# A transformer-style layer on eight cores: the output weights and a scratch tensor laid out row by row, stores given to another engine's queue, and a first piece of the second weight product moved between transposes

## The edit

`Wo` is laid out on the host so that each load of 256 columns reads one contiguous row of 4,096 values per partition, where it had read 16 pieces of 256 values. `S1sc` is kept as whole rows of a tile, so that a row load reads 2,048 contiguous values per partition, where it had read four pieces of 512. The first two of the four parts of `b1` are loaded once block 14 of the first product is done, the other two just ahead of the row parts that they go with. The stores of the `Wo` results are issued by SyncE, behind the row loads of a tile, no longer by ScalarE behind each eviction; the evictions stand one behind each gelu instead of two behind every other, and the first row steps between the gates are spread otherwise. In the second product the groups of pieces 0 and 1 with tiles 0 to 5 run between the transposes of tile 7, in other PSUM banks (`bank2`); and the last phase, which takes the pieces tile by tile, covers pieces 62 and 63 where it had covered 60 to 63.

```diff
@@ -32,7 +32,7 @@
     Wx_hbm = dram("Wx", [128, 16 * 320], F32)
     Wg_hbm = dram("Wg", [16, 128, 2048], F32)
     bgc_hbm = dram("bgc", [128, 16], F32)
-    Wo_hbm = dram("Wo", [D, D], F32)
+    Wo_hbm = dram("Wo", [8, 128, 16 * 256], F32)
     At_hbm = dram("At", [N, H], F32)
     Dpc_hbm = dram("Dpc", [128, 16], F32)
     w1_hbm = dram("w1blk", [64, 128, 2048], F32)
@@ -44,7 +44,7 @@
     bsel_hbm = dram("bsel", [64, H * 128], BF16)
     eyeb_hbm = dram("eyeb", [128, 128], BF16)
     out_hbm = dram("out", [TOWN, D], F32, "ExternalOutput")
-    S1_hbm = dram("S1sc", [8, 16, 128, 512], F32, "Internal")
+    S1_hbm = dram("S1sc", [8, 128, INNER], F32, "Internal")
     S2_hbm = dram("S2sc", [24, 128, 512], F32, "Internal")
     s_hbm = dram("ssc", [32, 128, 512], F32, "Internal")
     sg_hbm = dram("sgsc", [16, 128, 2048], BF16, "Internal")
@@ -110,8 +110,8 @@
 
 
 
-    ROW_DVE = [0] + [2 * c for c in range(1, 16)]
-    ROW_ACT = [0, 1, 3, 6, 8, 8, 10, 14, 18, 20, 22, 24, 24, 28, 32, 36]
+    ROW_DVE = [0, 1, 2, 4, 7, 10] + [2 * c for c in range(6, 16)]
+    ROW_ACT = [0, 1, 2, 3, 6, 8, 10, 14, 18, 20, 22, 24, 24, 28, 32, 36]
 
     TURN_MID = {7: (0, 0), 8: (0, 2), 14: (1, 1), 15: (1, 3)}
     TURN_END = {7: (0, 1), 8: (0, 3), 13: (1, 0), 14: (1, 2)}
@@ -125,10 +125,15 @@
         return {(2, 0): 5, (2, 2): 6, (3, 0): 14, (3, 2): 15, (4, 0): 23, (4, 2): 24}.get((t, j))
 
 
-    WO_GELU = {(3, 1): (5, 6), (3, 3): (7, 8), (4, 1): (14, 15), (4, 3): (16, 17), (5, 1): (23, 24), (5, 3): (25, 26)}
+    WO_GELU = {(3, 0): (5,), (3, 1): (6,), (3, 2): (7,), (3, 3): (8,), (4, 0): (14,), (4, 1): (15,), (4, 2): (16,),
+               (4, 3): (17,), (5, 0): (23,), (5, 1): (24,), (5, 2): (25,), (5, 3): (26,)}
     WO_SQUARE = {2: (0, 1), 3: (9, 10), 4: (18, 19), 5: (27, 28, 29, 30, 31)}
     WO_TURN = {(2, 3): (2, 3), (2, 7): (4,), (3, 1): (11,), (3, 3): (12,), (3, 7): (13,), (4, 1): (20,), (4, 3): (21,),
                (4, 7): (22,)}
+
+    def wo_stores(t):
+
+        return {2: range(0, 2), 3: range(2, 11), 4: range(11, 20), 5: range(20, 32)}.get(t, range(0))
 
 
     ORDER1 = [(q, True, False) for q in range(16)]
@@ -155,7 +160,7 @@
     KEPT2 = [sum(q >= 48 for q in ORDER2[:i + 1]) for i in range(64)]
 
     def f2_tile_end(db, t):
-        return 8 * (16 * db + 15) + t + 1 if db < 3 else 8 * 60 + 4 * (t + 1)
+        return 8 * (16 * db + 15) + t + 1 if db < 3 else 8 * 62 + 2 * (t + 1)
 
     with ExitStack() as ctx:
         base = nc.sbuf_base
@@ -308,6 +313,10 @@
         def wg_ready(c):
             return wg_in[c % 3], 16 * (c // 3 + 1)
 
+        def bank2(t):
+
+            return bank((0, 1, 2, 3, 6, 7, 4, 5)[t])
+
         def gate_banks(c):
             return pm[:, 3072:4096] if c % 2 else pm[:, 0:1024]
 
@@ -368,6 +377,12 @@
                         e.wait_ge(resum1, RESUMS1[i - 3])
                 e.dma_start(out=w1f[i % 3][:], in_=w1_hbm[q]).then_inc(w1_in[i % 3], 16)
 
+            def b1_load(c):
+                e.dma_start(out=b1B[:, c * 2048:(c + 1) * 2048], in_=b1B_hbm[:, c * 2048:(c + 1) * 2048]).then_inc(row_in[c], 16)
+
+            e.wait_ge(f1_done, BLOCK_END[14])
+            b1_load(0)
+            b1_load(1)
             e.wait_ge(f1_done, 128)
             for i in range(4):
                 e.wait_ge(s1_out[i], 16 * 32)
@@ -376,13 +391,19 @@
             e.wait_ge(resum1, 16)
             for t in range(8):
                 for c in range(4):
-                    if t == 0:
-                        e.dma_start(out=b1B[:, c * 2048:(c + 1) * 2048],
-                                    in_=b1B_hbm[:, c * 2048:(c + 1) * 2048]).then_inc(row_in[c], 16)
-                    else:
+                    if t == 0 and c >= 2:
+                        b1_load(c)
+                    if t >= 1:
                         e.wait_ge(q2_done, 8 * (t - 1) + 2 * c + 2)
-                    e.dma_start(out=row[:, c * 2048:(c + 1) * 2048].rearrange("p (b i) -> p b i", b=4),
-                                in_=S1_hbm[t, 4 * c:4 * c + 4].rearrange("b p i -> p b i")).then_inc(row_in[c], 16)
+                    e.dma_start(out=row[:, c * 2048:(c + 1) * 2048],
+                                in_=S1_hbm[t][:, c * 2048:(c + 1) * 2048]).then_inc(row_in[c], 16)
+                for u in wo_stores(t):
+
+                    p, t2 = u // 4, 2 * (u % 4)
+                    e.wait_ge(sev_done, u + 1)
+                    e.dma_start(out=s_hbm[8 * (p // 2) + t2:8 * (p // 2) + t2 + 2, :, 256 * (p % 2):256 * (p % 2) + 256
+                                          ].rearrange("t p c -> p t c"),
+                                in_=sev[u % 3].rearrange("p (t c) -> p t c", t=2)).then_inc(s_out[u % 3], 16)
 
             e.wait_ge(z_done, 32)
             def b2_load(db):
@@ -469,7 +490,7 @@
             def store1(n):
                 ib, t = GROUPS[n]
                 e.wait_ge((ev1_dve, ev1_act)[n % 2], n // 2 + 1)
-                e.dma_start(out=S1_hbm[t, ib], in_=ev1[n % 4][:]).then_inc(s1_out[n % 4], 16)
+                e.dma_start(out=S1_hbm[t][:, ib * 512:(ib + 1) * 512], in_=ev1[n % 4][:]).then_inc(s1_out[n % 4], 16)
 
             def evict1(n):
 
@@ -587,12 +608,6 @@
                 if u >= 3:
                     e.wait_ge(s_out[u % 3], 16 * (u // 3))
                 e.activation(out=sev[u % 3][:], in_=wo_bank(u), func=AF.Copy).then_inc(sev_done, 1)
-                e.wait_ge(sev_done, u + 1)
-
-                p, t = u // 4, 2 * (u % 4)
-                e.dma_start(out=s_hbm[8 * (p // 2) + t:8 * (p // 2) + t + 2, :, 256 * (p % 2):256 * (p % 2) + 256
-                                      ].rearrange("t p c -> p t c"),
-                            in_=sev[u % 3].rearrange("p (t c) -> p t c", t=2)).then_inc(s_out[u % 3], 16)
 
             def gelu(t, c):
                 rc = row[:, c * 2048:(c + 1) * 2048]
@@ -684,7 +699,7 @@
                     if q < 4:
                         e.wait_ge(q2_done, 64)
                     else:
-                        e.wait_ge(f2_done, 8 * (q - 3))
+                        e.wait_ge(f2_done, max(16, 8 * (q - 3)))
                     e.activation(out=sg2[q % 4][:], in_=w2f[i % 3][:], func=AF.Sign).then_inc(sgn2, 1)
                     if q % 3 == 2:
                         keep_signs((q - 2) // 3)
@@ -696,7 +711,7 @@
                     else:
                         for i in range(2):
                             e.wait_ge(s_out[i], 16 * 11)
-                    e.activation(out=zb8[v % 8][:], in_=bank(t), func=AF.Copy).then_inc(ev2_act, 1)
+                    e.activation(out=zb8[v % 8][:], in_=bank2(t), func=AF.Copy).then_inc(ev2_act, 1)
             for v in range(32):
                 e.wait_ge(fz_done, v + 1)
                 e.activation(out=z_place(v)[:], in_=z_place(v)[:], func=AF.Silu).then_inc(si_done, 1)
@@ -962,7 +977,7 @@
                     else:
                         for i in range(2):
                             e.wait_ge(s_out[i], 16 * 11)
-                    e.tensor_copy(zb8[v % 8][:], bank(t)).then_inc(ev2_dve, 1)
+                    e.tensor_copy(zb8[v % 8][:], bank2(t)).then_inc(ev2_dve, 1)
             e.wait_ge(al2_in, 16)
             e.reduce_sum(out=alphas[:, 3:4], in_=al2B[:], axis=AX.X).then_inc(al2_v, 1)
             e.wait_ge(al2_v, 2)
@@ -992,7 +1007,7 @@
                 else:
                     e.wait_ge(f2_done, f2_tile_end(3, t))
                     e.wait_ge(o_out[z_turn(v) % 6], 16 * (z_turn(v) // 6))
-                    acc = bank(t)
+                    acc = bank2(t)
                 e.scalar_tensor_tensor(out=z_place(v)[:], in0=acc, scalar=a1col[:, 16 + t:17 + t],
                                        in1=b2B[db % 2][:], op0=ALU.mult, op1=ALU.add).then_inc(fz_done, 1)
                 if v >= 1:
@@ -1170,41 +1185,52 @@
                                      wo_place(p)[:, k * 256:(k + 1) * 256], start=(k == 0), stop=(k == 15))
                 m.then_inc(wo_done, 1)
 
+
+            def group2(q, t):
+                db, g = q // 16, q % 16
+                if q == 0 and t == 0:
+                    e.wait_ge(sev_done, 32)
+                if q == 0:
+                    e.wait_ge(tev_done, 8 * (t + 1) if t < 6 else 64)
+                elif g == 0:
+                    e.wait_ge((ev2_dve, ev2_act)[t % 2], 4 * (db - 1) + t // 2 + 1)
+                for c in range(4):
+                    ic = 4 * g + c
+                    m = e.matmul(bank2(t), k2T[t][:, ic * 128:(ic + 1) * 128], sg2[q % 4][:, c * 512:(c + 1) * 512],
+                                 start=(ic == 0), stop=(ic == 63))
+                m.then_inc(f2_done, 1)
+
             for t in range(2, 8):
                 for u in wo_ahead(t):
                     wo_group(u)
                 for j in range(4):
                     turn_rows(t, j)
+                    if t == 7:
+
+                        if j % 2 == 0:
+                            e.wait_ge(sgn2, j // 2 + 1)
+                        for t2 in range(3 * (j % 2), 3 * (j % 2) + 3):
```

(31 more changed lines are left out.)

## The program it belongs to

```python
xn = layernorm(x)                                     # x: [4, 2048, 2048]
# recurrent half
p = xn @ Wx                                           # B, C, delta
gate = sigmoid(xn @ Wg + bg)
hs = scan(exp(delta * A) * h + delta * delta)         # over time
y = (einsum("blhn,bln->blh", hs, C)[..., None] + xg * Dp).reshape(...) * gate
s = y @ Wo                                            # Wo: [2048, 2048]
# feed-forward half, both products with quantized rows and signs of weights
h = bit_linear(xn, w1, b1, 2048)                      # w1: [8192, 2048]
h = gelu(h)
g = silu(bit_linear(h, w2, b2, 8192))                 # w2: [2048, 8192]
x = x + s * g

def bit_linear(x, w, b, dim):
    x = x / sqrt(mean(x * x) + 1e-6) * dim ** -0.5
    scale = 127 / max(abs(x))                         # per row
    q = clip(round(x * scale), -128, 127) / scale
    return q @ (sign(w) * mean(abs(w))).T + b
```

## Baseline

| what | us |
|---|---|
| time, median of 3 runs (lowest to highest) | 1529.72 (1527.73 to 1532.51) |
| the profiled execution's own time | 1525.64 |
| its span, slowest core | 1524.1 |
| spans of the eight cores | 1504.7 to 1524.1 |
| TensorE matmul busy | 1345.9 (88%) |
| VectorE busy | 997.5 (65%) |
| ScalarE busy | 854.8 (56%) |
| chain that ended last: TensorE, issue, DMA, VectorE, ScalarE | 59%, 12%, 11%, 8%, 7% |

### Its profile

The page is one execution under the profiler, slowest core; times in us unless marked ns, Lnnn a source line. Parts: engine busy times, 40 slices in busy tenths (PEclk is TensorE's granted clock), DMA queues, the critical chain, the costliest instruction groups (busy, mean ns, idle before and its releaser), DMA issues.

```text
span 1524.1 us, 20107 instructions; the slowest of 8 cores (1504.7 to 1524.1 us)
## 1 busy us (share of the span) xinstructions
PE 1345.9 (88%) x6978; PEld 649.4 (43%) x6978; DVE 997.5 (65%) x886; ACT 854.8 (56%) x746; POOL 69.6 (5%) x104
## 2 busy tenths in 40 slices
PE   2799998999999999998899986724999999999967
PEld 1344444443333333333445875612444444444433
DVE  6862457349999999963888774587544444432446
ACT  4652456249999989954577665888434334331111
POOL 1100001000000000001000001000001001000000
PEclk9999999999999999999899998855999999999989
DMA  9967658435566555549857598544868667649998
GB/s 299 328 226 196 224 201 273 135 111 192 196 206 202 198 189 189 189 111 259 146 130 170 174 228 186 156 143 154 311 214 274 248 224 294 229 164 193 282 258 275
DMA packets 110323, 319.21 MB, mean 209 GB/s; under 512 B 9600, under 2 KB 34176, under 8 KB 89040
## 3 DMA queue, kind: packets, MB, share of 16 engines
q1 hardware_dynamic: 55344, 222.32, 45.6%
q0 software_dynamic: 24640, 45.16, 14.0%
q10 hardware_dynamic: 30240, 50.46, 8.9%
HBM read 273.07 MB, written 62.92 MB: 220 GB/s over the span
## 4 chain that ended last, share of the span: by engine, by line
PE 59%; issue 12%; DMA 11%; DVE 8%; ACT 7%; ACTq 1%; SPq 1%; DVEq 0%; POOL 0%; POOLq 0%
PE pm L1190 29%; PE pm L1019 12%; PE pm L1103 5%; DVE d L820 4%; PE pm L1088 3%; PE pm L1169 3%; DMA row<-S1sc 3%; DMA WoB<-Wo 2%; PE pm L1066 2%; DMA w1f<-w1blk 2%; DMA S1sc<-ev 2%; PE pm L1127 1%; DVE d L828 1%; DVE ev L720 1%; PE pm L1078 1%
## 5 line engine op out<-in xcount | busy, mean ns | idle before, releaser
L1019 PE MATMUL pm<-sl,k1T 128*128 128x512 bf16 x2048 | 465.5, 384 | 19.3 <-ACT k1T L513 19.3
L1190 PE MATMUL pm<-sg,k2T 128*128 128x512 bf16 x2048 | 446.4, 381 | 14.0 <-DMA sg<-sgsc 12.6
L1019 PEld LDWEIGHTS pm<-sl,k1T 128*128 128x128 bf16 x2048 | 195.4, 99 | 286.6 <-issue 70.9
L1190 PEld LDWEIGHTS pm<-sg,k2T 128*128 128x128 bf16 x2048 | 201.1, 98 | 259.1 <-issue 20.4
L951 DVE TENSOR_REDUCE aw<-w2f 128x1 f32<-128x2048 f32 x64 | 145.7, 2284 | 141.4 <-DMA w2f<-w2blk 141.2
L688 ACT ACTIVATE sg<-w2f 128x2048 bf16<-128x2048 f32 x46 | 87.8, 1910 | 178.6 <-PE pm L1190 169.9
L1169 PE MATMUL pm<-WoB,yfB 128*128 128x256 bf16 x1024 | 118.7, 279 | 14.3 <-DMA WoB<-Wo 11.2
L460 ACT ACTIVATE sl<-w1f 128x2048 bf16<-128x2048 f32 x64 | 121.6, 1900 | 17.2 <-DMA w1f<-w1blk 9.4
L1103 PE MATMUL pm<-xnT_ow,WgB 128*128 128x512 bf16 x512 | 117.7, 388 | 1.2 <-DVE yfB L934 1.2
L1169 PEld LDWEIGHTS pm<-WoB,yfB 128*128 128x128 bf16 x1024 | 102.1, 100 | 29.3 <-issue 15.2
L713 DVE TENSOR_REDUCE aw<-w1f 128x1 f32<-128x2048 f32 x48 | 108.7, 2265 | 0.1
(11 more groups left out here) (111 smaller groups left out, 1265.2 us busy)
## 6 DMA issues: line engine op xcount, KB each, us to landing
w1f<-w1blk SPq DMA_DIRECT2D x80, 1024.0 KB, 5.5
w2f<-w2blk SPq DMA_DIRECT2D x64, 1024.0 KB, 6.7
S1sc<-ev ACTq DMA_DIRECT2D x128, 256.0 KB, 3.6
row<-S1sc SPq DMA_DIRECT2D x32, 1024.0 KB, 8.4
xt<-x_sh POOLq DMA_DIRECT2D x8, 1024.0 KB, 7.4
WgB<-Wg POOLq DMA_DIRECT2D x16, 512.0 KB, 7.0
WoB<-Wo POOLq DMA_DIRECT2D x8, 1024.0 KB, 17.8
ssc<-sev ACTq DMA_DIRECT2D x32, 256.0 KB, 3.8
```

What stands on the lines that cost most here:

```text
L1019: m = e.matmul(bank(n % 4), k1T[:, k * TOWN + t * 128:k * TOWN + (t + 1) * 128], sl_of(ib)[:, k * 512:(k + 1) * 512], start=(k == 0), stop ...
L1190: m = e.matmul(bank(t), k2T[t][:, ic * 128:(ic + 1) * 128], sg2[q % 4][:, c * 512:(c + 1) * 512], start=(ic == 0), stop=(ic == 63))
```

## A guess before measuring

Limits were TensorE between the gates, a chain of VectorE, ScalarE and row loads in the row work, and the closing's own transfers. Gains of 11 + 17 + 5 + 2 = 35 us take 1529.7 to about 1495 us, range 1483 to 1512.

## Measured

Faster: a run takes 1.0% less time than it did.

The changed kernel takes 1515.93 us (median of four runs, 1512.57 to 1516.39) where the kernel before took 1531.12 us beside it (1527.73 to 1533.01): a ratio of 0.9895, 95% interval 0.9872 to 0.9917. That is 15 us faster, where 35 were forecast. The profiled execution took 1515.85 us; its slowest core is core 6.

A forecast was written before the change was run, and what follows sets the result against it.

The forecast's parts named there:

- 17 us in the row work: Row work: contiguous Wo 9 us, stores 7 less 4 given back, shorter row waits 5, together 17 us saved.
- Wo, 9 us: Row work: contiguous Wo should end nearly all of TensorE's 11.2 us wait for Wo, saving 9 us.
- Stores, 3 us net: Row work: evictions freed of issuing stores save 7 us; 4 given back as SyncE's stores stand behind four row loads.
- strongest way to a slower kernel: Tiles 3 to 5: evictions wait some 10 us each for stores, closing absorbs gates' gain; about 1536 us, slower 0.03.
- Row waits, 5 us: Row work, tiles 3 to 7: shorter waits for rows save 5 us.
- Gates, 11 us: Between the gates: row parts come in time, ending TensorE's 9.1 us halt; with the slow clock that follows, 11 us saved.
- Early groups of the second product, 5 us: Between tile 7's first transpose and the second product: early groups fit into TensorE's 6 us free, saving 5 us.
- The end, 2 us: Last phase: the 12.63 us wait for signs goes, but the closing is held by its own transfers; 2 us come through.

## Afterwards

### Why the prediction was wrong

The direction was right, the size was not: 35 us were forecast, 15 measured, and the time lies above the range.

**Main cause.** In tiles 4 and 5 of the row work, row loads, loads of Wo and stores fly at the same time over the same transfer engines, and what one of them gained another lost: the two tiles took 92.2 us before and 93.7 after. TensorE's wait for Wo, 3 to 11 us a core, fell to nothing, as forecast; but in the row work VectorE went on waiting for rows (20.0 us on the mean core before, 18.0 after), and ScalarE's evictions began to wait for stores (1.2 us before, 21.5 after). With the three Wo loads of this time cut to a sixteenth the two tiles took 78.8 us, VectorE waited 6.9 us for rows and ScalarE 7.4 for stores, and the kernel was 0.9% (14 us) faster than the changed one: its time is 0.9802 of the kernel before, the changed kernel's 0.9895.

While these loads fly the transfer engines have little to spare. In the changed kernel's slowest core they were busy 0.89 of the time from 876 to 905 us and 0.93 from 918 to 950; over the whole of the two tiles it was 0.68 and 0.70 on the mean core, since they rest between (0.18 from 905 to 918 us). The trace of before showed the same: 0.72 and 0.74 over tiles 4 and 5, and on its slowest core, from 924 to 950 us (from:to, length, busy time of PE, PEld, DVE, ACT and POOL with instructions, clock, share of the transfer engines, GB/s),

```profile
924.00:950.00 26.00, 13.59 (x124) 10.94 (x125) 13.41 (x13) 9.79 (x10) 2.33 (x2) 0.74 1.05 226
```

a share of 1.05 (a packet counts in the window in which it begins, so that the share can pass 1).

**The step that failed: 17 us in the row work.** The forecast added 9 us for Wo, 7 for the stores less 4 given back, and 5 for shorter row waits, each from its own row of the profile, as if these transfers did not touch each other. The row work from the first Wo group to tile 7's rounding shrank by 3.1 us. The runs give it step by step: 216.7 us before; 218.4 with both layouts and the stores as before and everything else changed; 228.9 with whole rows added; 218.3 with contiguous Wo added to that; 213.6 with the stores given to SyncE, which is the changed kernel. Term by term:

- Wo, 9 us: beside whole rows the layout is worth that (10.6 us of row work; 0.6% of the time between two kernels that differ in it alone, both with stores by ScalarE). But it only pays back what whole rows cost: with row loads in 8 KB pieces and Wo in its old small ones, Wo's seventh part took 28.9 us to land and tile 5 61.2 us; with 2 KB row pieces they took 19.9 and 52.4. Alone in the kernel before, contiguous Wo shortened the row work by 3.0 us, delayed tile 0's rows between the gates, and made the kernel 0.45% slower.
- Stores, 3 us net: with the stores on ScalarE again the row work took 218.3 us against 213.6, so they are worth some 5 us. The forecast saw that evictions would wait behind row loads, and named 10 us of it in each of tiles 3 to 5 as its strongest way to a slower kernel. Such waits came, nearly 10 us at once in tiles 4 and 5; but with the evictions of a tile all put behind its fourth gelu ScalarE waited 14 us less and the row work shrank by only 4.3. ScalarE's own queue has long waits for stores too (10.3 us a core, 8.09 at once).
- Row waits, 5 us: with the scratch tensor in blocks again the row work took 216.3 us, 2.7 more, and the kernel's time did not rise.

The Trainium skill, on the page "DMA: Bandwidth & Descriptors", section "Issuing engines are not separate DMA queues", says that transfers started by ScalarE, SyncE or GpSimd run on the same 16 engines and interleave. The runs agree: VectorE's wait for rows in the row work was 18.5 us a core with the stores on ScalarE's queue and 18.0 on SyncE's. On the same page of the Trainium skill, the section "Queues, rings and completion order" says that an engine drains a whole packet from one ring before it turns to the next. That larger pieces would then hold an engine longer is our inference; it fits the 28.9 against 19.9 us, but no run shows single packets taking turns.

**Gates, 11 us: mis-sized, 4.1 measured.** The forecast took TensorE's 9.1 us halt for VectorE's gate sums on the slowest core as gain, with a slow clock behind it. On the other cores that halt was 6.3 to 10.4 us, 7.8 on the mean of all. After the change VectorE waited for no rows between the gates, and 0.7 us of the halt was left. But TensorE's next limit was near: on the mean core it now waited 3.3 us for the first rounded rows (the last line below is that wait on the slowest core), so that all its idle time between the gates fell from 11.7 to 9.1 us only. Another 1.4 us came from shorter busy time, at a granted clock of 0.98 where it had been 0.96. Tile 0's first rounding came 4.6 us sooner after the end of the first product (63.0 us against 67.6). Neither layout nor the stores bring this gain: with the scratch tensor in blocks the gates took 141.5 us all the same, and 141.1 with both layouts and the stores as before. That leaves the early b1 and the new spread of row steps, which no run took apart.

```profile
733.60 0.59 PE L1129 MATMUL pm<-yhl,selst_t 64*128 64x512 bf16 x2 [0.70 <-DVE sf L945]
735.44 5.14 PE L1118 MATMUL pm<-xnT_ow,WgB 128*128 128x512 bf16 x16 [1.25 <-DVE yfB L949]
742.76 1.10 PE L1142 MATMUL pm<-eyeb_t,k2c 128*128 128x128 bf16 x16 [2.18 <-DVE k2c L927]
```

**Early groups of the second product, 5 us: right, 7.2 measured.** The stretch from tile 7's first rounding to the sign of piece 16 fell from 105.4 to 98.2 us, and stood at 98.1 to 98.4 in every run that had these groups (105.3 in the one run without them). No run took out these groups alone.

**The end, 2 us: the mechanism was right, nothing came through.** The forecast said that the closing is held by its own transfers. It took 122.8 us before and 122.7 after, although TensorE was done 20 us sooner; with the last phase over pieces 60 to 63 again, and TensorE standing 12.69 us ahead of it, the kernel took 0.9887 of the time before, the same. So what makes TensorE end sooner within the closing does not count here.

**Left open.** The stretch from the exchange of w2's mean to the closing's first step took 22.4 us before and 20.3 with contiguous Wo alone, but 23.4 to 26.3 us in the nine kernels with the changed second product, some 2 us more on average. Nearly all of it is the two transfers of that exchange: the write of the sums landed after 14.6 us before and 16.6 after, the load that reads them back after 6.3 and 8.0. Why these take longer stays open.

### What to carry to other kernels

Before adding up the worth of several transfers made faster, look at the share of the transfer engines in the window where they fly: where it is near 1, as in the 26 us before the change that are shown above, the transfers share one resource, and a wait that vanishes on one engine can come up on another. Test it by cutting one of the transfers to a sliver, which shows in one run what it costs the others. And where a stage keeps its length although the engine beside it is done sooner, as the closing here (122.8 and 122.7 us), count only what starts it earlier.

### What the runs showed of the hardware

- A busy share is not the profile's GB/s. After the change, at 0.93 busy the engines moved 238 GB/s in tile 5's window, at 0.66 busy 245 GB/s in tile 7's. Much of this is the counting: a load of Wo on GpSimd's queue, which turns fp32 into bf16 on its way, reads 2,048 KB and is counted with the 1,024 KB that it writes. With the bytes that it reads tile 5's window has 303 GB/s. From 840 to 960 us that queue took 20.3% of the engines for 4.19 MB written, which are 8.39 MB read, and SyncE's 48.9% for 18.93 MB, nearly the same share for a megabyte read (queue, kind: packets, MB, share):

```profile
q1 hardware_dynamic: 8502, 18.93, 48.9%
q0 software_dynamic: 576, 4.19, 20.3%
```

- Larger pieces in one queue lengthened the loads with small pieces in another: with 8 KB row pieces instead of 2 KB ones, the load of Wo's seventh part in small pieces took 28.9 us instead of 19.9. The other way round, with Wo in long pieces and rows in 2 KB ones, the longest load of a row part of tile 0 on the eight cores took 37.9 us, where it had taken 24.2 with Wo in small pieces (20.8 and 19.0 on the mean).
- A write of 128 single values of 4 bytes took 25.41 us in the chain of waits of the changed kernel's slowest core (11.8 to 20.6 us on the other cores), and TensorE then stood 8.1 us waiting for signs that GpSimd issues behind it:

```profile
1360.25 25.41 DMA al2sc<-alphas
...
1386.73 8.18 DMA sg<-sgsc
```
